# Context projections of two attentions: two-pass float32 products replaced by three float32r products of split operands

### Which function is being tuned?

```python
x = x + tanh(g_xattn[0]) * silu_attention(layernorm(x), ctx, mask)    # k = ctx @ Wk.T + bk, v = ctx @ Wv.T + bv
x = x + tanh(g_ffn[0])   * experts(layernorm(x))                      # 12 routed experts and a shared one
x = x + tanh(g_xattn[1]) * softmax_attention(layernorm(x), ctx, mask) # k = ctx @ Wk.T, v = ctx @ Wv.T
x = x + tanh(g_ffn[1])   * gated_experts(layernorm(x))
```

### What was edited?

The context and the two weights of each projection are written as a high float32r part and a low remainder, and each float32 product becomes three float32r products: high by high, high by low, low by high. In the first attention GpSimd splits both weights before the first batch and each context after it has spread the queries of the batch before; batch 0 stays as it was. In the second attention ScalarE makes the high parts and VectorE the low parts of weights and contexts, from context 3 on; contexts 0, 1 and 2 stay as they were. The loads of contexts wait for the split of an earlier context instead of its projection. Keys get 376 columns instead of 375.

```diff
 def load_context(sp, d, m, b, u):
-    hold(sp, m.kv_done, 4 * (b - 1), m.passed)
+    if b > 4:
+        sp.wait_ge(m.c_split, b - 4)
+    else:
+        hold(sp, m.kv_done, 4 * (b - 1), m.passed)
...
+def project_split_context(pe, m, b, banks):
+    u = b % 2
+    pe.wait_ge(m.c_split, b - 2)
+    for part in range(4):
+        bank = banks[part]
+        if part < 2:
+            pe.wait_ge(m.kv_copied, 2 * (b - 1) + part + 1)
+            for t in ((0, 1) if part == 0 else (2,)):
+                n = 0
+                for ca, wa in ((0, 0), (0, 1), (1, 0)):
+                    for k in range(KD):
+                        mm = pe.matmul(bank[:KW, (t % 2) * D:(t % 2 + 1) * D], m.cs[:, u, ca, k, t * KW:(t + 1) * KW],
+                                       m.wvs[:, wa, k, :], start=n == 0, stop=n == 3 * KD - 1)
+                        n += 1
+        else:
+            pe.wait_ge(m.kl_done, 2 * (b - 1) + part - 1)
+            n = 0
+            for wa, ca in ((0, 0), (0, 1), (1, 0)):
+                for k in range(KD):
+                    mm = pe.matmul(bank[:, 0:EVEN], m.wks[:, wa, k, (part - 2) * 128:(part - 1) * 128], m.cs[:, u, ca, k, :],
+                                   start=n == 0, stop=n == 3 * KD - 1)
+                    n += 1
+        mm.then_inc(m.kv_done, 1)
+
+def high_split_context(act, m, b):
+    u = b % 2
+    act.wait_ge(m.ctx_in[u], 8 * (b - u) + 16)
+    above(act, m.kv_done, 4 * (b - 1) if b > 4 else 0)
+    act.activation(m.cs[:, u, 0, :, 0:KEYS], m.ctxT[:, u, :, :], ACT.Copy).then_inc(m.c_high, 1)
+
+def low_split_context(dve, m, b):
+    u = b % 2
+    dve.wait_ge(m.c_high, b - 2)
+    dve.tensor_tensor(m.cs[:, u, 1, :, 0:KEYS], m.ctxT[:, u, :, :], m.cs[:, u, 0, :, 0:KEYS].bitcast(F32),
+                      ALU.subtract).then_inc(m.c_split, 1)
...
 # first attention, SyncE: context(b, u)
-                    hold(sp, v_done, 2 * (b - 1), m.passed)
+                    if known(b, 2):
+                        sp.wait_ge(v_done, 2)
+                    else:
+                        hold(sp, c_split, b - 2, m.passed)
...
 # first attention, GpSimd: spread_low(b, u), after the four products of batch b
+                    if not known(b, B - 1):
+                        split_context(b + 1, 1 - u)
...
+                def split_weights(w, ws, landed, n):
+                    pool.wait_ge(landed, 16)
+                    pool.tensor_copy(ws[:, 0, :, :], w[:]).then_inc(w_high, 1)
+                    pool.wait_ge(w_high, n)
+                    pool.tensor_tensor(ws[:, 1, :, :], w[:], ws[:, 0, :, :].bitcast(F32), ALU.subtract).then_inc(w_split, 1)
+
+                def split_context(b, u):
+                    hold(pool, ctx_in[u], 8 * (b - u) + 16, m.passed)
+                    hold(pool, v_done, 2 * (b - 1), m.passed)
+                    pool.tensor_copy(cs[:, u, 0, :, 0:KEYS], ctxT[:, u, :, :]).then_inc(c_high, 1)
+                    hold(pool, c_high, b, m.passed)
+                    pool.tensor_tensor(cs[:, u, 1, :, 0:KEYS], ctxT[:, u, :, :], cs[:, u, 0, :, 0:KEYS].bitcast(F32),
+                                       ALU.subtract).then_inc(c_split, 1)
...
+                pool.memset(cs[:, :, :, :, KEYS:EVEN].bitcast(F32), 0.0).then_inc(w_split, 1)
+                split_weights(wk, wks, wk_in, 1)
+                split_weights(wv, wvs, wv_in, 2)
                 pool.wait_ge(ql_copied, NQ)
...
 # first attention, TensorE: project_keys and project_values of batches 1 to 7
-                    pe.wait_ge(ctx_in[u], 8 * (b - u) + 16)
+                    pe.wait_ge(c_split, b)
...
-                            mm = pe.matmul(m.bank[3 + half][:, 0:KEYS], wk[:, k, half * 128:(half + 1) * 128], ctxT[:, u, k, :],
-                                           start=k == 0, stop=k == KD - 1)
+                        n = 0
+                        for wa, ca in ((0, 0), (0, 1), (1, 0)):
+                            for k in range(KD):
+                                mm = pe.matmul(m.bank[3 + half][:, 0:EVEN], wks[:, wa, k, half * 128:(half + 1) * 128], cs[:, u, ca, k, :],
+                                               start=n == 0, stop=n == 3 * KD - 1)
+                                n += 1
...
 # second attention, ScalarE
+                for w, ws in ((m.wv1, m.wvs), (m.wk1, m.wks)):
+                    act.activation(ws[:, 0, :, :], w[:], ACT.Copy).then_inc(w_high, 1)
+                high_split_context(act, m, 3)
                 for b in range(2, 5):
                     copy_context(act, m, b, m.bank[2:6])
+                    high_split_context(act, m, b + 2)
                 half_rows_deviations(0)
                 copy_context(act, m, 5, m.bank[2:6])
+                high_split_context(act, m, 7)
...
 # second attention, VectorE
+                low_split_context(dve, m, 3)
                 low_context(dve, m, 2, m.bank[2:6])
                 add_rows(0)
+                low_split_context(dve, m, 4)
                 add_rows(1)
                 low_context(dve, m, 3, m.bank[2:6])
+                low_split_context(dve, m, 5)
                 add_rows(2)
                 add_rows(3)
                 low_context(dve, m, 4, m.bank[2:6])
+                low_split_context(dve, m, 6)
                 normalise_half(0)
                 add_rows(4)
                 low_context(dve, m, 5, m.bank[2:6])
+                low_split_context(dve, m, 7)
...
 # second attention, TensorE
-                for b in range(2, 6):
-                    project_context(pe, m, b, m.bank[2:6])
+                project_context(pe, m, 2, m.bank[2:6])
+                pe.wait_ge(w_split, 3)
+                for b in range(3, 6):
+                    project_split_context(pe, m, b, m.bank[2:6])
                 turn_rows(0)
                 project_queries(0)
                 for b in (6, 7):
-                    project_context(pe, m, b, m.bank[2:6])
+                    project_split_context(pe, m, b, m.bank[2:6])
```

More of the change, by code:

```diff
@@ L194, in build @@
         m.rows_in, m.turned, m.turned_copied = (ctx.enter_context(nc.semaphore(n)) for n in ("slots_in", "slots_turned", "slots_copied"))
+        m.c_high, m.c_split = ctx.enter_context(nc.semaphore("ctx_high")), ctx.enter_context(nc.semaphore("ctx_split"))
         m.later_in = ctx.enter_context(nc.semaphore("later_in"))
@@ L364, in silu_attention_phase @@
         bv = sb("bv", [KW, D])
-        ctxT = sb("ctxT0", [128, 2, KD, KEYS])
+        ctxT = m.ctxT
+        cs = sb("cs0", [128, 2, 2, KD, EVEN], F32R)
+        wks, wvs = sb("wks0", [128, 2, KD, D], F32R), sb("wvs0", [128, 2, KD, D], F32R)
         ks = sb("ks0", [128, 2, NQ, KEYS], F32R)
@@ L396, in silu_attention_phase @@
         v_zero = sem("v_zero")
+        w_high, w_split, c_high, c_split = (sem(n) for n in ("w_high", "w_split", "c_high", "c_split"))
         def head(g, j):
@@ L590, in _, with project_first_keys, project_first_values @@
             def _(pe):
+                def project_first_keys():
+                    pe.wait_ge(ctx_in[0], 16)
+                    for half in range(KD):
+                        for k in range(KD):
+                            mm = pe.matmul(m.bank[3 + half][:, 0:KEYS], wk[:, k, half * 128:(half + 1) * 128], ctxT[:, 0, k, :],
+                                           start=k == 0, stop=k == KD - 1)
+                        mm.then_inc(k_done, 1)
+                def project_first_values():
+                    for t in range(KT):
+                        if t != 1:
+                            pe.wait_ge(kl_done, t // 2 + 1)
+                        for k in range(KD):
+                            mm = pe.matmul(m.bank[3 + t // 2][:KW, (t % 2) * D:(t % 2 + 1) * D], ctxT[:, 0, k, t * KW:(t + 1) * KW],
+                                           wv[:, k, :], start=k == 0, stop=k == KD - 1)
+                        if t > 0:
+                            mm.then_inc(v_done, 1)
                 def project_keys(b, u):
-                    pe.wait_ge(ctx_in[u], 8 * (b - u) + 16)
+                    pe.wait_ge(c_split, b)
                     for half in range(KD):
                         above(pe, v_copied, 2 * (b - 1) + half + 1)
-                        for k in range(KD):
-                            mm = pe.matmul(m.bank[3 + half][:, 0:KEYS], wk[:, k, half * 128:(half + 1) * 128], ctxT[:, u, k, :],
-                                           start=k == 0, stop=k == KD - 1)
+                        n = 0
+                        for wa, ca in ((0, 0), (0, 1), (1, 0)):
+                            for k in range(KD):
+                                mm = pe.matmul(m.bank[3 + half][:, 0:EVEN], wks[:, wa, k, half * 128:(half + 1) * 128], cs[:, u, ca, k, :],
+                                               start=n == 0, stop=n == 3 * KD - 1)
+                                n += 1
                         mm.then_inc(k_done, 1)
@@ L603, in project_values @@
                             pe.wait_ge(kl_done, KD * b + t // 2 + 1)
-                        for k in range(KD):
```

(27 more changed lines are left out.)

### What did one profiled run look like?

How to read it: one execution, slowest core, us unless ns; L and a number is a source line. 1 busy time by engine, 2 the same in 40 slices (tenths; PEclk the granted TensorE clock), 3 DMA queues, 4 the chain that set the end, 5 groups by cost and what they waited for, 6 DMA issues and landing times. The chain is left out here.

```text
span 679.5 us, 14214 instructions
## 1 busy us (share of the span) xinstructions
PE 617.1 (91%) x4611; PEld 488.2 (72%) x4612; DVE 387.4 (57%) x1087; ACT 315.3 (46%) x864; POOL 144.8 (21%) x159
## 2 busy tenths in 40 slices
PE   3888989997889899999999999989999997899897
PEld 1456666774745799999999896658888886535675
DVE  3477887887242222222222223758898875498666
ACT  1675666664221122222222223469999983465100
POOL 2252333302044460000000006620100020082000
PEclk9999999999699999999999999989999997899899
DMA  7172222024922159786955516876698810300000
GB/s 219 51 201 55 76 66 56 23 70 159 397 96 68 53 190 274 216 247 202 320 179 178 179 31 185 263 199 121 133 173 164 164 41 1 122 21 0 15 20 21
DMA packets 63628, 89.16 MB, mean 131 GB/s; under 512 B 18889, under 2 KB 56058, under 8 KB 63322
## 3 DMA queue, kind: packets, MB, share of 16 engines
q1 hardware_dynamic: 51576, 56.95, 30.7%
q10 hardware_dynamic: 8194, 20.79, 9.7%
q0 software_dynamic: 3808, 10.78, 5.7%
HBM read 67.49 MB, written 17.94 MB: 126 GB/s over the span
## 5 line engine op out<-in xcount | busy, mean ns | idle before, releaser
L1030 PEld LDWEIGHTS bank<-xgT,w 128*128 128x128 f32 x1008 | 115.3, 192 | 9.0 <-issue 8.3
L1030 PE MATMUL bank<-xgT,w 128*128 128x128 f32 x1008 | 116.6, 276 | 5.5 <-issue 5.4
L986 ACT ACTIVATE gel_e<-bank,b 128x128 f32<-128x128 f32 x126 | 39.5, 364 | 136.6 <-PE bank L1030 136.6
L1006 DVE SCALAR_TENSOR_TENSOR act_e<-bank,b,gel_e 128x128 f32<-128x128 f32 x126 | 38.4, 347 | 96.5 <-ACT gel_e L986 96.5
L1269 ACT ACTIVATE ys<-xn,least 112x375 f32<-112x375 f32 x128 | 76.6, 602 | 1.2 <-DVE least L1351 0.8
L1351 DVE CUSTOM_DVE_ANT_0 xn<-bank,bias 112x375 f32<-112x375 f32 x128 | 65.5, 545 | 13.1 <-PE bank L1478 11.7
L540 DVE TENSOR_TENSOR attn<-attn,keep 125x448 f32<-125x448 f32 x96 | 63.7, 724 | 11.3 <-ACT attn L510 11.0
L1485 PE MATMUL bank<-const,ys 112*125 112x112 f32 x384 | 62.6, 273 | 0.1
L1485 PEld LDWEIGHTS bank<-const,ys 112*125 112x125 f32 x384 | 60.8, 192 | 1.6 <-issue 0.6
L510 ACT ACTIVATE attn<-bank 125x448 f32<-125x448 f32 x96 | 45.2, 545 | 30.6 <-PE bank L638 30.4
L1038 PE MATMUL bank<-w,act_e 128*128 128x256 f32 x252 | 57.9, 379 | 0.0
(11 more groups left out here) (251 smaller groups left out, 1012.4 us busy)
## 6 DMA issues: line engine op xcount, KB each, us to landing
w<-in_L_ffn_We ACTq DMA_DIRECT2D x10, 1536.0 KB, 6.8
w<-in_L_ffn_We SPq DMA_DIRECT2D x12, 768.0 KB, 6.8
ks<-keys SPq DMA_DIRECT2D x24, 375.0 KB, 6.3
ctxT<-in_ctxT SPq DMA_DIRECT2D x16, 375.0 KB, 3.9
keys<-halves SPq DMA_DIRECT2D x8, 750.0 KB, 6.0
xg<-zeros SPq DMA_DIRECT2D x7, 512.0 KB, 10.3
qd<-queries SPq DMA_DIRECT2D x60, 56.0 KB, 7.3
w<-in_L_ffn_We SPq DMA_DIRECT2D x2, 1536.0 KB, 9.0
```

The source lines that it names most:

```text
L986: ins = act.activation(gel[:, c, i, :], m.bank[c][:, (2 + i) * SLOT:(3 + i) * SLOT], ACT.Gelu, bias=m.b1[:, u, HM + 2 * c + i:HM + 2 * c + ...
L1006: ins = dve.scalar_tensor_tensor(out=act_e[:, 2 * c + i, :], in0=m.bank[c][:, i * SLOT:(i + 1) * SLOT], scalar=m.b1[:, u, 2 * c + i:2 * c ...
L1030: mm = pe.matmul(m.bank[c][:, i * SLOT:(i + 1) * SLOT], m.w1[:, u, k, part * 128:(part + 1) * 128], m.xgT[:, k, :], start=k == 0, stop=k = ...
```

### What were the times without the change?

| | before |
|---|---|
| median of 3 runs | 682.03 us (678.5 to 682.45) |
| the profiled execution, its own time | 681.17 us |
| its span in the profile | 679.5 us |
| TensorE busy (PE) | 617.1 us, 91% |
| VectorE (DVE) | 387.4 us, 57% |
| ScalarE (ACT) | 315.3 us, 46% |
| GpSimd (POOL) | 144.8 us, 21% |
| mean granted clock of TensorE | 0.977 of full speed |

### What was predicted before the run?

TensorE was taken to set the pace where the change acts. Gains of 3 us in seven batches and 3 us in the second opening, less 1 us ahead of batch 1, took 5 us off 682.03: 677 us, range 670 to 685.

### Did it help?

Run time went up by 2.5%.

The changed kernel takes 701.0 us (median of 4, 697.81 to 701.83) against 682.24 us (median of 4): 1.0251 times as long, 95% interval 1.0211 to 1.029, or 17 us more. It is slower, and outside the range of the prediction.

What follows compares the result with a forecast made beforehand.

Steps and rivals of the forecast that it cites:

- The saving of TensorE per context: Context projections in both attentions: 4.2 us instead of 5.12, 0.9 us less each, 11 us for 12 contexts if unhindered.
- TensorE sets the pace: First attention and opening of the second: TensorE, busy 8 or 9 tenths of the first's slices, was taken to bound both.
- Seven batches of 0.4 us kept: First attention: of 0.9 us saved per batch 0.4 counted as kept, 3 us in seven batches.
- GpSimd slows VectorE: First attention: the split adds 3 to 4 us of GpSimd per batch, costing VectorE some 1 to 1.5 us.
- the strongest way to a slower kernel: First attention: batches wait for VectorE, slowed by GpSimd; 0.7 us net in each of seven, 687 us; slower by over 1%: 0.12.
- 1 us lost ahead of batch 1: First attention: the split stands behind the first spreading, with only two groups of scores to cover it; 1 us lost.
- The opening: Second attention's opening: about 1.5 us lost at context 4, later loads start earlier; 3 of 4.5 us kept.

Runs made afterwards that it cites:

- early contexts: Changed kernel with second-attention contexts 4 and 5 loaded into free memory and all four loads ahead of the stores: 1.0083 to the kernel before, 689.38 us.

### Why was the prediction wrong?

The change gave each float32 projection of a context to three float32r products. I had forecast 677 us (670 to 685) from 682; it took 701.0 us, 2.5% more than before. The main cause is that the shorter products save nothing where a batch waits for other engines (15.71 us a batch before and after), while the splits make TensorE wait for transfers. Two places carry the loss: the opening of the second attention, 50.65 us instead of 43.39, and one stall in the first attention, which with its clock cost 6.4 us. Single batches at the lower clock add 1.4 us each. I had given a kernel slower by over 1% a chance of 0.12, and by another way than the one it came.

- **The saving of TensorE per context: right.** I had 4.2 us instead of 5.12. In the opening with early contexts one took 4.20 us (450.84 to 455.04), before the change 5.11 (440.60 to 445.71); in the first attention TensorE saved 0.93 us a batch.
- **"TensorE sets the pace" in the first attention: wrong.** This is the step that failed first. I took it from 8 to 9 tenths of busy time. A batch took 15.71 us before and 15.71 or 15.72 after, because it is a ring: half of the key projection, then high keys, spreading and silu on ScalarE (2.4, 2.3 us and on), then masks, values and masks on VectorE, all back to back, and only then TensorE. TensorE waited 1.12 us for VectorE in each batch before; that wait was in the timeline I had read, and it says that TensorE had slack. Afterwards it waits 2.01 us. In the ring itself TensorE gave back only some 0.2 us, and the last three masks took 0.34 us more, with GpSimd's spreading of the queries now starting ahead of them. Seven batches of 0.4 us kept were none.
- **GpSimd slows VectorE: true, and of no account in a batch.** I forecast 1 to 1.5 us a batch for it and made it the strongest way to a slower kernel. The split of a context takes GpSimd 2.6 us (0.80 and 1.83), where I had put 3 to 4. Six masks (the masking of the scores on VectorE) did take 4.76 to 4.96 us instead of 3.42 to 3.63, and the low keys left 1.1 us later, for which TensorE then waited 0.8 us. With these splits cut to 8 columns six masks took 3.29 to 3.42 us, the wait for the low keys was gone, and the one batch that kept the full clock still took 15.71. Only masks in the ring count, and those stand beside the spreading, which was there before (3.16 us for three, 3.50 now). The Trainium skill ("SBUF — State Buffer", section "Who interferes with whom") says that a VectorE instruction with two inputs in SBUF contends with a GpSimd instruction that reads SBUF; the masks have two such inputs, and the trace agrees: 0.57 us each alone, 1.05 beside the spreading.
- **The loads of later weights: left out of the sum.** I had counted 1 us lost ahead of batch 1 for the split itself. But the same queue issues ten loads, 2.8 MB together, behind it, which then ran beside the copy of the low keys: a wait of 8.13 us where there had been 3.14. With the loads issued before the first spreading the first attention took 124.46 us instead of 131.45, and that wait was under 1 us; in the timed runs the gain was 0.8%, with overlapping intervals. Moved behind batch 6 they only stalled another batch, by 4.7 us.
- **The clock: left out of the sum.** In some batches the granted clock fell to 0.50 (1.2 GHz) behind TensorE's longer waits, and these took 17.0 to 17.3 us instead of 15.7. In the six profiled kernels with the changed first attention it was 14 of the 29 batches that had no stall by the loads: none in one kernel, two in three, four in two. In the two kernels whose first attention is the old one it was none of ten. In the opening it cost 1.6 to 2.8 us: the first projection of queries took 4.84 to 6.09 us in the five profiled kernels that split contexts there and load them as the changed one does, and 3.27 us in the three others. That the waits bring the fall on is argued from this; no run held the clock and kept the waits. The Trainium skill ("TensorE: Matmul & The Clock Gate", section "HAM oscillation — how this bites in real kernels") describes a loop in which a wait for a transfer sends the engine back to the lower level in every pass. These runs agree that the level can fall again and again within a loop with waits, at 1.4 us a time, but here it did in about half of the batches.
- **The opening: wrong in sign.** I lost 1.5 us at context 4 and kept 3 in all, on the ground that later loads start earlier. Contexts 5 and 6 were issued some 1.6 us earlier, but context 5 landed no earlier. ScalarE waits in order for each context to land (13.2 us in four pieces), holds back the copies of the context before, and so delays what hangs on them. TensorE's waits for splits, low keys and normalised rows came to 10.0 us instead of 1.5, against some 4.6 us that the products of five contexts saved. With contexts 4 to 7 loaded ahead of the stores, two of them into memory of their own, and all splits and products kept, the opening took 41.60 us instead of 50.65. So it was the landing of the contexts in front of two more steps, and not the added work of VectorE and ScalarE; with that work in it the opening was still 1.8 us shorter than before the change (43.39). In the timed runs this kernel measured 1.0083 against 1.0251.

Halves taken alone measured 1.0089 (first attention) and 1.0147 (second attention) against 1.0251 for both. What stays open: what decides in which batch the clock falls. With TensorE waiting some 2 us a batch in both, it fell in four of five batches of one profiled run and in none of another, so its share of the timed difference is known only per batch. The kernel before varied too: 16 executions on one chip took 679.6 to 687.5 us at mean granted clocks of 0.976 to 0.965. Open is also why the second attention proper was 3 us longer in one profiled run; I found no cause for it in the change.

### What carries over to other kernels?

A busy share of nine tenths does not make an engine the one that sets the pace: if it waits once in every period for another engine, follow that wait back around the loop, and what is saved outside the ring is worth nothing until the ring is shorter. A step put between the landing of a transfer and its consumer also delays what stands behind it in that engine's order; start the transfer earlier by at least that much before adding the step. When work is added to a queue that also issues bulk loads, look at what those loads will run beside at their new time.

### What did the runs show of the hardware?

Float32r products of 256 columns, 18 in a row, followed each other in 0.12 us (2.15 us for all in the opening with early contexts), and the unchanged work next to the projections got shorter too, by 0.19 us in two places of each batch. In the six profiled kernels with the changed first attention, one wait of 2.0 to 2.1 us in a batch of 15.7 us was followed by a fall of the granted clock to 0.50 in 11 of 16 batches, and two waits, of 0.5 to 0.9 and 1.0 to 1.5 us, in 3 of 13. One wait of 1.1 us a batch was followed by none in ten batches of two kernels. Each 187.5 KB piece of the low keys landed 3.0 us after its issue on quiet transfer engines, 6.2 us after it behind the 2.8 MB of loads, and 9.6 us after it beside them.
